# The output added ahead of the first maxima, and further products without use, in a chain of attentions and mixtures

## The edit

VectorE adds the projected output right after the reciprocal, ahead of the weighted output and of the first maxima, and waits there for the first half of the scores too; the first merge moves behind the first maxima, the rotation ahead of the second merge, and the statistics of the merged tile around the second maxima. In the rotating attention TensorE makes one product of 512 columns without use between its waits and the second half of the scores. `few_heads` makes three products of 384 columns without use ahead of its scores, where it made two. In the first steps of both pipelines, while there is no unit to score or spread yet, five products of 512 columns without use are added per step.

```diff
--- before.py
+++ after.py
@@ -879,6 +879,8 @@
                 b = at(TURN, BURSTS)
                 k, s, c, d, e, o = (at(lag) for lag in (TURN, INPUT, SCORE, SPREAD, WEIGH, PROJECT))
                 r = rope and at(Q_ROW)
+                if k and not d:
+                    keep_busy(pe, g, pST[:, G - 1, :], 5)
                 if d:
                     pe.wait_ge(maxed, d.n * 2 + 2)
                     if rope:
@@ -907,6 +909,8 @@
                     pe.wait_ge(maxed, c.n * 2 + 1)
                     if o:
                         pe.wait_ge(added, o.n + 1)
+                    if rope and d:
+                        keep_busy(pe, g, pS[:, 1, :], 1)
                     score(c, 1)
                 if e:
                     weigh(e)
@@ -1015,27 +1019,23 @@
                         dve.wait_ge(q_made, upto(f.n + NORM - Q_ROW, NT))
                     dve.wait_ge(projected, cnt(f.n - 1))
                     dve.reciprocal(over[:, :], pO[:, TOTAL]).then_inc(divided, 1)
-                if n:
-                    dve.wait_ge(y_in[n.v], n.round * (16 * CHOICES) + 16 * CHOICES)
-                    takes(n, 0)
+                if o:
+                    dve.wait_ge(projected, o.n + 1)
+                    dve.wait_ge(biased, o.n + 1)
+                    if c:
+                        dve.wait_ge(scored, c.n * G + HALF)
+                    dve.scalar_tensor_tensor(tile_of(g.x, o.n), pS[:, 0, OUT], gate, tile_of(g.x, o.n), ALU.mult,
+                                             ALU.add).then_inc(added, 1)
                 if f:
                     dve.wait_ge(divided, f.n * 2 + 1)
                     dve.tensor_tensor(oT[:, f.two, :], pO[:, O], over[:, :], ALU.mult).then_inc(divided, 1)
                 if c:
                     dve.wait_ge(scored, c.n * G + HALF)
-                    if o:
-                        dve.wait_ge(projected, o.n + 1)
                     dve.wait_ge(max_turned, cnt(c.n - 1))
                     largest(c, 0)
                 if n:
-                    dve.wait_ge(merged, n.n * MERGES + 1)
-                    takes(n, 1)
-                if p:
-                    dve.wait_ge(merged, cnt(p.n - 3) * MERGES)
-                    dve.tensor_scalar(where[:, p.v, :], tile_of(g.slots2, p.n), 1.0, None, ALU.mult
-                                      ).then_inc(placed, 1)
-                if n:
-                    dve.wait_ge(merged, n.n * MERGES + 2)
+                    dve.wait_ge(y_in[n.v], n.round * (16 * CHOICES) + 16 * CHOICES)
+                    takes(n, 0)
                 if r:
                     dve.wait_ge(q_made, r.n + 1)
                     dve.wait_ge(q_rowed, cnt(r.n - 1))
@@ -1044,33 +1044,34 @@
                                       g.turns_q[:, bass.ds(r.n, 1), :].rearrange("p a (c f) -> p (a c) f", c=2
                                                                                  ).unsqueeze(2).broadcast_to(
                                           [P, 2, H, W]), ALU.mult).then_inc(turns, 1)
+                if n:
+                    dve.wait_ge(merged, n.n * MERGES + 1)
+                    takes(n, 1)
+                    dve.wait_ge(merged, n.n * MERGES + 2)
+                if p:
+                    dve.wait_ge(merged, cnt(p.n - 3) * MERGES)
+                    dve.tensor_scalar(where[:, p.v, :], tile_of(g.slots2, p.n), 1.0, None, ALU.mult
+                                      ).then_inc(placed, 1)
                 elif n:
                     carry()
                 if n:
                     dve.bn_stats(bn6[:, n.v, :], x_n).then_inc(merged, 1)
                     dve.wait_ge(merged, n.n * MERGES + 3)
-                if n and not o:
-                    carry()
-                if o:
-                    dve.wait_ge(projected, o.n + 1)
-                    dve.wait_ge(biased, o.n + 1)
-                    dve.scalar_tensor_tensor(tile_of(g.x, o.n), pS[:, 0, OUT], gate, tile_of(g.x, o.n), ALU.mult,
-                                             ALU.add).then_inc(added, 1)
-                if n:
-                    dve.bn_aggr(mv[:, n.v, :], bn6[:, n.v, :]).then_inc(merged, 1)
-                if n:
-                    dve.wait_ge(merged, n.n * MERGES + 4)
-                    dve.wait_ge(scaled, cnt(n.n - 3) * SCALES)
-                    dve.tensor_tensor(moments[:, n.v, :], mv[:, n.v, :], signs[:, :], ALU.mult).then_inc(merged, 1)
                 if o:
                     dve.wait_ge(added, o.n + 1)
                 if c:
                     dve.wait_ge(scored, c.n * G + G)
                     largest(c, 1)
-                elif o:
+                elif o or n:
                     carry()
+                if n:
+                    dve.bn_aggr(mv[:, n.v, :], bn6[:, n.v, :]).then_inc(merged, 1)
                 if o:
                     dve.bn_stats(tile_of(g.bn6, o.n), tile_of(g.x, o.n))
+                if n:
+                    dve.wait_ge(merged, n.n * MERGES + 4)
+                    dve.wait_ge(scaled, cnt(n.n - 3) * SCALES)
+                    dve.tensor_tensor(moments[:, n.v, :], mv[:, n.v, :], signs[:, :], ALU.mult).then_inc(merged, 1)
             pipeline(dve, NT, PROJECT, 4, step)
 
 
@@ -1174,7 +1175,7 @@
 
             def score(c):
                 pe.wait_ge(exped, c.n * H)
-                for h in range(2):
+                for h in range(3):
                     keep_busy(pe, g, pS[:, h, :], 1, 384)
                 pe.wait_ge(level_in[c.v], c.round * 16 + 16)
                 for h in range(H):
@@ -1236,6 +1237,8 @@
             def step(at):
                 b = at(TURN, BURSTS)
                 k, q, c, e, t, o = (at(lag) for lag in (TURN, QK, SCORE, SPREAD, O_TURN, PROJECT))
+                if k and not c:
+                    keep_busy(pe, g, pS[:, 3, :], 5)
                 if c:
                     score(c)
                 if o:
```

## What the kernel has to compute

```python
x = x + jnp.tanh(g_xattn[0]) * L0_xattn(layernorm(x), ctx)
x = x + jnp.tanh(g_ffn[0]) * L0_ffn(layernorm(x))
x = x + jnp.tanh(g_xattn[1]) * L1_xattn(layernorm(x), ctx, ctx)        # 16 heads of 8
x = x + jnp.tanh(g_ffn[1]) * L1_ffn(layernorm(x))                      # 8 experts, top 2
x = x + jnp.tanh(g_xattn[2]) * L2_xattn(layernorm(x), ctx, mask)       # 4 heads of 32, one key head
x = x + jnp.tanh(g_ffn[2]) * L2_ffn(layernorm(x))                      # 8 experts, top 2
x = x + jnp.tanh(g_xattn[3]) * L3_xattn(layernorm(x), ctx, ctx, pos)   # 16 heads of 8, rotated queries
x = x + jnp.tanh(g_ffn[3]) * L3_ffn(layernorm(x))                      # experts choose tokens

def L3_xattn(query, key, value, pos):
    q = (query @ Wq.T + bq).reshape(B, T, 16, 8); k, v likewise from the context
    q = apply_rope(q, pos)
    attn = softmax(einsum('bthd,bmhd->bhtm', q, k) / sqrt(8))
    return einsum('bhtm,bmhd->bthd', attn, v).reshape(B, T, D) @ Wo.T + bo
```

## The kernel as it stood

| what | value |
|---|---|
| time, median of 3 runs | 1530.68 us (1524.78 to 1541.61) |
| the profiled execution, its own time | 1531.03 us |
| its span in the trace | 1529.2 us |
| mean granted TensorE clock, share of full speed | 0.851 |
| busy TensorE / VectorE / ScalarE / GpSimd | 77% / 60% / 44% / 44% |
| first to last score of layer 1's attention (no rotation) | about 215 to 420 us |
| of layer 2's attention (4 heads) | about 616 to 769 us |
| of layer 3's attention (rotation) | about 1045 to 1305 us |
| one addition of the output, one weighted output, on VectorE | 0.34 us, 0.28 us |
| TensorE's wait for the output's addition, layer 1 | 13.1 us in 28 waits, longest 1.0 |

### Its profile

The page is one execution under the profiler, slowest core; times in us unless marked ns, Lnnn a source line. Parts: engine busy times, 40 slices in busy tenths (PEclk is TensorE's granted clock), DMA queues, the critical chain, the costliest instruction groups (busy, mean ns, idle before and its releaser), DMA issues. The chain is left out here.

```text
span 1529.2 us, 39416 instructions
## 1 busy us (share of the span) xinstructions
PE 1174.6 (77%) x13146; PEld 952.1 (62%) x13146; DVE 913.0 (60%) x2773; ACT 676.9 (44%) x1868; POOL 672.8 (44%) x1010
## 2 busy tenths in 40 slices
PE   3777969999845994999982899938998889653664
PEld 2556937777534994788861799935666666442332
DVE  4664646666674444676748799946555565477221
ACT  4764525554346441443525677723333333144221
POOL 1774432232126662755303644258655543000686
PEclk8997969999976997887975899967878899765898
DMA  4004000000013983211110666511000000230232
GB/s 125 16 10 151 1 9 9 7 7 5 2 56 121 279 269 88 52 42 38 29 56 0 191 192 187 160 38 32 20 20 22 18 12 4 105 90 5 39 45 32
DMA packets 105987, 98.75 MB, mean 65 GB/s; under 512 B 35404, under 2 KB 81292, under 8 KB 105068
## 3 DMA queue, kind: packets, MB, share of 16 engines
q1 hardware_dynamic: 91564, 74.78, 16.7%
q0 software_dynamic: 14272, 22.04, 6.9%
HBM read 75.58 MB, written 19.92 MB: 62 GB/s over the span
## 5 line engine op out<-in xcount | busy, mean ns | idle before, releaser
L833 PE MATMUL a_pS<-a_kS,a_qT 32*128 32x308 f32 x512 | 107.7, 496 | 46.0 <-DVE g_x L1057 42.3
L989 DVE TENSOR_REDUCE a_nmax<-a_pS 128x8 f32<-128x616 f32 x128 | 102.0, 797 | 67.1 <-PE a_pS L833 67.1
L954 ACT ACTIVATE a_exT<-a_pST 77x2048 f32<-77x2048 f32 x64 | 119.9, 1874 | 31.3 <-PE a_pST L859 31.3
L932 ACT ACTIVATE a_kT<-a_pF,g_b_l 128x77 f32<-128x77 f32 x64 | 20.9, 326 | 250.3 <-PE a_pF L850 236.4
L814 POOL TENSOR_TENSOR a_kS<-a_kT,a_quad 128x308 f32<-128x308 f32 x64 | 44.8, 700 | 133.1 <-ACT a_xT L940 125.9
L2115 POOL DMA_INDIRECT m2e_xg<-rows,m_index x71 | 67.6, 952 | 71.6 <-PE m2e_pX L2156 64.9
L833 PEld LDWEIGHTS a_pS<-a_kS,a_qT 32*128 32x128 f32 x512 | 42.7, 197 | 70.2 <-issue 36.9
L859 PE MATMUL a_pST<-a_qM,a_kS 32*77 32x128 f32 x2048 | 85.5, 283 | 1.1 <-DVE a_qM L1009 1.1
L2115 POOL DMA_INDIRECT m1e_xg<-rows,m_index x71 | 67.3, 947 | 33.2 <-PE m1e_pX L2156 24.6
L2164 PE MATMUL m1e_pU<-m1e_xT,m1e_w_up 128*128 128x128 f32 x568 | 78.4, 283 | 1.9 <-DVE m1e_hT L2238 1.9
L2164 PE MATMUL m2e_pU<-m2e_xT,m2e_w_up 128*128 128x128 f32 x568 | 76.6, 279 | 0.7 <-issue 0.7
(11 more groups left out here) (518 smaller groups left out, 3542.0 us busy)
## 6 DMA issues: line engine op xcount, KB each, us to landing
m2e_w_up<-in_up SPq DMA_DIRECT2D x71, 258.0 KB
m1e_w_up<-in_up SPq DMA_DIRECT2D x71, 256.0 KB
results<-m1e_y SPq DMA_DIRECT2D x71, 64.0 KB
results<-m2e_y SPq DMA_DIRECT2D x71, 64.0 KB
a_ctxT<-in_ctxT SPq DMA_DIRECT2D x96, 38.5 KB, 1.7
g_x<-in_x SPq DMA_DIRECT2D x2, 1024.0 KB, 6.7
g_down_swiglu<-in_down SPq DMA_DIRECT2D x2, 1024.0 KB, 7.8
g_down<-in_down SPq DMA_DIRECT2D x1, 2048.0 KB, 10.5
```

The lines of the kernel that those rows point to most:

```text
L833: pe.matmul(pS[:, i, 0:J * S], group(qT, r)[:, c.v, :], group(kS, r)[:, c.v, :, :].rearrange("p j s -> p (j s)"), start=True, stop=True).t ...
L954: act.activation(exT[:, d.two, :].rearrange("s (q x) -> s q x", q=G), pST[0:S, :, :], ACT.Exp, scale=float(W) ** -0.5).then_inc(exped, 1)
L989: return dve.tensor_reduce(to, pS[:, :, 0:J * S].rearrange("p q (i j s) -> p q i j s", s=S, j=SIDE), AX.X, ALU.max, negate=True).then_inc( ...
```

## A guess before measuring

Where the change acts, TensorE was taken to set the pace. Terms of 25 less 3 less 9 plus 13 gave about 26 us gained, so 1505 us, between 1488 and 1522.

## Measured

The edit saved 3.0% of the run time.

The changed kernel takes 1484.96 us (median of 4 runs, 1482.28 to 1487.04); beside it the kernel before took 1529.38 us. The ratio is 0.9696, with a 95% interval of 0.9637 to 0.9755: 3.0% faster. The profiled executions have spans of 1529.2 and 1482.1 us, a difference of 47.1 us.

A forecast was written before the change was run, and what follows sets the result against it.

The forecast's parts named there:

- The wait: Rotating attention, before the second scores: TensorE waits some 0.15 us instead of 1.46; net about 0.95 us in 26 units, 25 us.
- The product in the rotating units: Rotating attention, behind TensorE's wait: one product of 512 columns without use costs in full, 0.25 to 0.45 us.
- The clock: Rotating and 4-head attention: fewer gaps raise the granted clock from 0.87 and 0.86, giving back 10 to 14 us over both.
- The third product of the 4-head attention: 4-head attention: it costs 0.2 to 0.4 us in 32 units, 6 to 12 us, say 9.
- The products in the ramps: First steps of the pipelines: the added products fall into waits and cost nothing.
- The attention without rotation: There the order hardly matters; waiting for the first scores ahead of the addition may cost 0.1 us a unit, 3 us.
- The sum: Whole kernel: 25 less 3 less 9 plus 13, about 26 us gained.
- The rival that was named: Clock does not rise, first maxima come as late as the addition did: about 1553 us; slower by over 1% given 0.05.

## Afterwards

### Why the prediction was right about the way and wrong about the size

The main cause of the measured gain is VectorE's new order in the rotating attention. With that order alone, and none of the products, the kernel took 1476.3 us against 1531.0, a ratio of 0.965 (0.9595 to 0.9705), so it brings at least the gain of the whole change, 0.9696 (0.9637 to 0.9755). It ends TensorE's wait for the output's addition, and the granted clock, which fell again and again behind that wait, stays at 1.00. The changed kernel takes 1485.0 us; I predicted 1505, and 1488 at the low end.

**The wait: right.** The prediction had TensorE idle 1.46 us before the second half of the scores, because VectorE merged, rotated and took statistics before it added the output, and said that with the addition put first some 0.15 us would be left. After the change the 29.2 us of waits for the addition are gone; in one unit of the changed kernel the load of the product's weights waits 0.16 us for the maxima, and the matmuls note no wait. The prediction counted 26 units with 0.95 us each net of the product, 25 us. Measured over the 22 units in which results of the mixture are still merged: 1.35 us each for the wait (8.07 us with the gap only filled, 6.72 with the order) less 0.30 for the product, 23 us. That the sizes agree so well is in part luck: the sum took the 1.46 us of one unit for all 26 waits, whose mean is 1.12, and in the last six of them, behind the merging, the wait was only 0.26 to 1.04 us.

**The product in the rotating units: right.** Estimated at 0.25 to 0.45 us and at no use but the clock; it costs 0.3 us, 7.02 us a unit with it and 6.71 without. For the clock it turned out to have no use at all: with the order and without the product the granted clock is 1.00 just the same, and with the product and without the order it is 0.87 and the kernel takes 1547.6 us.

**The clock: this step failed, by its size.** The prediction put what a steadier clock gives back at "10 to 14 us over both" attentions. In the rotating attention alone it is 24 us: with four products put into the idle gap, where they delay nothing, the order left as it was, units fell from 9.15 to 8.07 us in the mean over 22 units and the kernel to 1510.4 us (1531.0 without). The prediction gave no working for its number, and its own rows point higher: a mean clock of 0.87 over the 201 us of these 22 units leaves up to 0.13 x 201 = 26 us unused, an estimate as if all of a unit hung on TensorE's clock. A better number stood in the trace of before: units at the full clock, 2.4 GHz, took 8.0 to 8.2 us, those in which it fell to the other level, 1.2 GHz, up to 10.9, and the mean was 9.15. The excess of the mean over 8.1, times 22, is 23 us, and it needs no guess of how much of a unit hangs on the clock. A mean clock alone can mislead: in the kernel before with one product put behind the gap it was 0.87 over the middle 140 us, where without that product it was 0.84, and the kernel with the product is slower (1547.6 us).

The Trainium skill, in "TensorE: Matmul & The Clock Gate", section "A second HAM failure mode: psum-queue depth-cycling", tells of a kernel in which short idles between groups of matmuls, often repeated, made the clock swing between its two levels. The traces here agree: gaps of 0.8 to 1.6 us, in 20 of the 22 units, go with a clock that swings between 1.00 and 0.50, and the same kernel with the gap filled shows 1.00.

**The third product of the 4-head attention: the second step that failed.** The prediction charged it 6 to 12 us, by a pair of such products that took 0.83 us. That pair ran at a granted clock of 0.50; at 1.00 two take 0.49 us and three 0.66. And even this difference does not show: at the full clock a unit takes 4.6 to 4.8 us with two products and with three, and from the start of the products to the next unit's first matmul 1.72 us pass either way, so the third falls into time in which TensorE would wait. With it alone the kernel took 1525.8 us against 1531.2, a ratio of 0.9985 (0.9951 to 1.0019), which is no measurable difference. Its trace shows the attention 4 us shorter, with fewer units at the low clock, and in the changed kernel that attention is 4.3 us shorter; that the product is the cause of these 4 us is not shown.

**The products in the ramps: right, as far as the traces show.** They were to cost nothing. With VectorE's order alone, without them, the attention without rotation took 218.1 us and the rotating one 248.9; with them, and still without the product in the rotating units, 218.4 and 248.2.

**The attention without rotation: right, a little short.** The 3 us forecast for the wait on the first scores became 4.9 us, with a unit of 6.19 us instead of 6.03. The addition reads a corner of the bank into which TensorE writes the first scores, and the change has it wait for them, so it does not start right after the reciprocal; in one unit VectorE sits idle 0.34 us there (the addition is L1027; the last bracket names who it waited for):

```profile
364.11 0.35 DVE L1027 SCALAR_TENSOR_TENSOR g_x<-a_pS,g_tanh_gate,g_x 128x128 f32 x1 [0.34 <-PE a_pS L833]
```

and TensorE's waits at the second scores grow from 13.1 us for the addition and 1.2 for the maxima to 18.9 us, all for the maxima:

```profile
PE a_pS L833 <- DVE a_nmax L993: 18.9, 30, 0.9
```

That the addition must wait although it reads other columns is what the Trainium skill, "PSUM — Partial Sum Buffer", section "PSUM bank collisions raise a hardware error", asks for: two engines are to be kept apart by bank, not by address. No run here lets them overlap.

**The sum.** Forecast: 25 less 3 less 9 plus 13, about 26 us. Measured, by the traces: 23 for the wait net of the product, 24 for the clock, 4 in the 4-head attention, less 5 in the one without rotation, together 46 us, where the spans differ by 47.1. The clock and the third product together were forecast at 4 us and came to 28, 24 more; the other two terms came to 4 less.

**The rival that was named**, that the maxima would come as late as the addition had and the clock would not rise, came true in neither part. What remained open: whether the third product's 4 us are more than chance, and which of VectorE's moves counts, since the addition, the merges, the rotation and the statistics were only moved together; that it is the addition rests on the wait that is gone.

### What to carry to other kernels

When an engine stalls on a small result of another engine, look at what that engine does between having its inputs and getting to that result, and move the result ahead of work that nobody waits for. A gap on TensorE that comes back in unit after unit, as here, is to be priced twice, by the time it takes and by the clock that it lets fall; the second price is read from the trace as the mean unit less a unit at the full clock (here 9.15 less 8.1 us), and can be measured by filling the gap with products that delay nothing. The time of a product is to be read at the clock at which it will run: a pair took 0.83 us at 0.50 and 0.49 at 1.00. Once the gap is closed, products kept only for the clock are to be taken out again: here one of them cost 0.3 us in each unit for nothing.

### What the runs showed of the hardware

With one idle stretch of 0.8 to 1.6 us in most units of the rotating attention the granted clock fell to 0.50 again and again (0.84 over 140 us), while in the attention without rotation waits of about half a microsecond in units of 6.0 us went with 1.00 through its middle (235 to 300 us), and so did the 0.6 us left over when the gap was filled with four products. One product put right behind the gap, which left the gap itself as long as it was, did not hold the clock: 0.87 over the same 140 us.
